# The B·du products of a Mamba scan: two VectorE instructions of 512 columns made into one of 1024, the B row read twice by a broadcast

## The chip, the cores and the metric

One core of a Trainium2 chip runs the whole kernel. The metric is the device time of one execution in microseconds (us). The kernel before was timed three times; its median is 502.92 us (501.48 to 504.22).

## What is computed

A hybrid block on inputs of 2 sequences by 1024 positions by 128 features: a Mamba layer, a small feed-forward net, attention, and the feed-forward net again, with a normalisation ahead of each. The change lies in the selective scan of the Mamba layer. Cut to what matters:

```python
# u, delta: (B, L, 256); Bm, Cm: (B, L, 16); A: (256, 16)
def step(h, inp):
    d_t, B_t, C_t, u_t = inp
    dA = jnp.exp(d_t[..., None] * A)
    h = dA * h + (d_t * u_t)[..., None] * B_t[:, None, :]
    y = jnp.einsum('ben,bn->be', h, C_t)
    return (h, y)
```

The term that the change touches is `(d_t * u_t) * B_t`: for each of 16 states, the product of delta·u (called `du`) with one row of B.

## The kernel before

The 256 channels lie on 128 partitions in two halves (`EH = 2`, index `h`), and time runs along the free dimension in chunks of 512 columns (`CH`). So there are four passes `q` (2 sequences of 2 chunks), and each pass goes through 16 states. One state is a small pipeline over all engines:

- PE spreads the B row of a state over the 128 partitions with a selector matmul into one PSUM bank (`b_row`, bank `BB`, L1208).
- ACT writes the decay `exp(delta·a)` of each half to its own PSUM bank (`decays`, L624).
- DVE multiplies the B row with `du` of each half into a slot of `dbu` (`drive`, L884) and then runs one scan for each half (`scan`, L898), which reads the decay and `dbu` and writes a slot of `hs`.
- POOL multiplies `hs` with the C row (`products`, L470), and PE sums these products over the states in PSUM (`y_sum`, L1214).

`dbu`, `hs` and `prod` have four slots, that is two states. Each engine has its program written out by hand, and engines meet by counting semaphores: `B_ready` (a B row is in PSUM), `dbu_ready` (a product is made), `dA_ready` (a decay is made), `h_ready` (a scan is done), `prod_ready` and others. The order on DVE comes from

```python
def scan_state(q, i, r):
    if not (isinstance(i, int) and i * NPT + r == NST - 1):
        drive(q, i + (r + 1) // NPT, (r + 1) % NPT)
    scan(q, i, r)
```

so the drive of state n+1 stands ahead of the two scans of state n, and right behind the two scans of state n-1, unless other work stands between. That other work is placed by hand: in the first two passes the table `BESIDE` lists it by state (norms, `du` and `b3` of later chunks); in the last two, attention runs beside the scan, and in each group of four states DVE makes a row maximum (L977, L979) after the second, an addition (L991) after the third, and a reciprocal (L985) after the fourth. The drive of state n+1 writes the slots that the scans of state n-1 have read, and so waits for `h_ready`. On a pass's first state, `first_drive` (which stands behind the last scans of the pass before) writes slots read two states earlier.

Of the kernel before, what the change touches and what calls it, by code (L numbers as in the profile page):

```python
# [13 lines left out]
ALU = mybir.AluOpType  # L14
# [5 lines left out]
P = 128  # L20
BATCH, SEQ, D = 2, 1024, 128
TILES = SEQ // P
E, NST, RANK, KCONV = 256, 16, 64, 4
EH = E // P
F = 512
FC = F // P
CH = 512
# [3 lines left out]
SLOTS = 4  # L31
STEPS = NST * EH
NPT = 4
# [14 lines left out]
DA, BB, YY, SIDE = 0, 2, 3, 5  # L48
# [99 lines left out]
def build(nc, hidden, norm_w, w_in, conv_w, w_x, w_dt, b_dt, a_log, d_param, w_out,  # L148
          w_q, w_k, w_v, w1, b1, phases, q_real, q_imag, w2, b2, out):
    with ExitStack() as ctx:  # L150
        def sb(name, shape, dt=F32):
            return ctx.enter_context(nc.sbuf_tensor(name, shape, dt))

        def sem(name):
            return ctx.enter_context(nc.semaphore(name))
# [54 lines left out]
        du = sb("du", [P, BATCH, EH, SEQ])  # L210
# [5 lines left out]
        dbu = sb("dbu", [P, SLOTS, CH])  # L216
# [28 lines left out]
        ps = ctx.enter_context(nc.psum_tensor("ps", [P, 8, CH], F32))  # L245
# [35 lines left out]
        B_ready = sem("B_ready")  # L281
        dbu_ready = sem("dbu_ready")
        h_ready = sem("h_ready")
# [42 lines left out]
        def is0(v):  # L326
            return isinstance(v, int) and v == 0
# [455 lines left out]
        def _(dve):  # L783
            chain = Chain(dve, dve_chain)
            v_ = nc.vector
# [90 lines left out]
            def drive(q, i, r):  # L876

                b, c = q // NCH, q % NCH
                for h in range(EH):
                    if h == 0:  # L880
                        dve.wait_ge(B_ready, i * NPT + (q * NST + r + 1))
                    if not (q == 0 and is0(i) and r < 2):
                        dve.wait_ge(h_ready, i * (2 * NPT) + (q * STEPS + 2 * r + h + 1 - SLOTS))
                    v_.tensor_tensor(dbu[:, (2 * r + h) % SLOTS, :], ps[:, BB, :], du[:, b, h, c * CH:(c + 1) * CH], ALU.mult)\  # L884
                        .then_inc(dbu_ready, 1)

            def scan(q, i, r):

# [12 lines left out]
            def first_drive(q):  # L901
                dve.wait_ge(du_ready, q + 1)
                drive(q, 0, 0)
# [6 lines that stand above are left out]
# [95 lines left out]
            kk, r = trig[:, 2, :], trig[:, 3, :]  # L1005
# [457 lines left out]
```

## Time and profile before

| | |
|---|---|
| median of 3 runs | 502.92 us (501.48 to 504.22) |
| the profiled execution's own time | 503.81 us |
| its span, first to last instruction | 502.0 us |
| mean granted TensorE clock | 0.92 |
| busy: PE, DVE, ACT, POOL | 387.6, 386.4, 257.9, 240.2 us |

The time of the profiled execution is the span and some 1.8 us around it. The shares of busy time are means over stages: the four scan passes lie between about 45 and 197 us and between 239 and 371 us of the span; the feed-forward nets and the second sequence's attention fill the rest.

### The profile page before, as it was taken

What the parts mean: (1) busy time and instruction counts of PE and PEld (TensorE: products, weight loads), DVE (VectorE), ACT (ScalarE), POOL (GpSimd) and SP (SyncE); (2) the same over time, 40 slices, a digit from 0 to 9 for tenths busy, and PEclk for the clock granted to TensorE, in tenths of its full rate; (3) what the DMA queues carried; (4) which work ended last, traced back from release to release, by engine and by line L of the source; (5) the groups of instructions that cost most, each with busy time, mean ns of one, the idle gap of its engine ahead of it and who ended that gap; (6) DMA issues with size and microseconds to landing.
All of it is one profiled execution on the core that took longest, in us unless ns stands there. A gap on an engine that the chain in (4) does not pass through costs nothing. (4 is left out here: it accounts for less than half of the span.)

```text
span 502.0 us, 4868 instructions
## 1 busy us (share of the span) xinstructions
PE 387.6 (77%) x1408; PEld 217.6 (43%) x1408; DVE 386.4 (77%) x666; ACT 257.9 (51%) x443; POOL 240.2 (48%) x251
## 2 busy tenths in 40 slices
PE   0392996698799886586697896988768886799875
PEld 0130442243344322463244452644345665477654
DVE  4825998998759998563899999999956987255556
ACT  2025556844257667361655653555435884434463
POOL 3700775375436779305366665566834542200340
PEclk9995898889799979885999998999978998999979
DMA  7004300432001322000021121000000000000001
GB/s 216 19 4 166 132 37 3 134 118 84 0 1 35 136 84 84 4 0 1 2 84 61 66 84 42 1 1 0 3 0 0 1 21 22 1 0 2 1 0 42
DMA packets 15723, 21.22 MB, mean 42 GB/s; under 512 B 2000, under 2 KB 6928, under 8 KB 15696
## 3 DMA queue, kind: packets, MB, share of 16 engines
q1 hardware_dynamic: 15696, 20.90, 12.6%
q8 instruction: 11, 0.18, 0.2%
q14 instruction: 16, 0.13, 0.1%
HBM read 19.72 MB, written 1.18 MB: 42 GB/s over the span
## 5 line engine op out<-in xcount | busy, mean ns | idle before, releaser
L470 POOL TENSOR_TENSOR prod<-hs,c_all 128x512 f32<-128x512 f32 x128 | 163.8, 1301 | 119.7 <-DVE hs L898 72.4
L1214 PE MATMUL ps<-prod,ident 128*128 128x512 f32 x256 | 132.2, 639 | 7.9 <-DVE y L917 4.4
L624 ACT ACTIVATE ps<-delta,a_sb 128x512 f32<-128x512 f32 x128 | 88.3, 693 | 84.4 <-DVE hs L898 82.8
L884 DVE TENSOR_TENSOR dbu<-ps,du 128x512 f32<-128x512 f32 x128 | 81.8, 681 | 18.1 <-PE ps L1208 18.0
L898 DVE TENSOR_TENSOR_SCAN hs<-ps,state,dbu 128x512 f32<-128x512 f32 x64 | 78.3, 1266 | 6.0 <-issue 6.0
L898 DVE TENSOR_TENSOR_SCAN hs<-ps,dbu 128x512 f32<-128x512 f32 x64 | 74.5, 1208 | 1.9 <-DVE dbu L884 1.9
L1214 PEld LDWEIGHTS ps<-prod,ident 128*128 128x128 f32 x256 | 50.6, 202 | 57.6 <-issue 36.1
L425 POOL TENSOR_TENSOR rstd<-var_eps,minus_half 128x4 f32<-128x4 f32 (+1 forms) x16 | 19.5, 1221 | 98.1 <-DVE var_eps L802 97.0
L1208 PE MATMUL ps<-b,bsel 96*128 96x512 bf16 x64 | 25.8, 402 | 42.8 <-DVE dbu L884 36.0
L1267 PE MATMUL ps<-xnT,w_sb 128*128 128x512 f32 x64 | 39.5, 714 | 8.6 <-DVE y L917 4.1
L1275 PEld LDWEIGHTS ps<-w_sb,u 128*128 128x128 f32 x256 | 35.8, 208 | 19.6 <-DVE u L948 12.3
L1275 PE MATMUL ps<-w_sb,u 128*128 128x128 f32 x256 | 38.2, 297 | 7.7 <-DVE u L948 7.7
L942 DVE SCALAR_TENSOR_TENSOR u<-delta,coef,ps 128x512 f32<-128x512 f32 x32 | 23.8, 745 | 19.4 <-ACT delta L657 18.9
L1328 PEld LDWEIGHTS ps<-ebuf,delta 128*128 128x128 f32 x256 | 32.5, 200 | 11.5 <-issue 11.5
L1208 PEld LDWEIGHTS ps<-b,bsel 96*128 96x128 bf16 x64 | 6.2, 97 | 72.0 <-DVE dbu L884 60.1
L1328 PE MATMUL ps<-ebuf,delta 128*128 128x128 f32 x256 | 33.1, 285 | 4.1 <-DVE rinv L985 2.1
L934 DVE SCALAR_TENSOR_TENSOR ebuf<-s2buf,sbuf_ 128x512 f32<-128x512 f32 x32 | 26.9, 842 | 7.3 <-ACT s2buf L653 7.3
L1173 PE MATMUL ps<-xnT,wconv 128*128 128x512 f32 x64 | 32.1, 635 | 0.0
L558 ACT COPY xnT<-ps 128x512 f32<-128x512 f32 x16 | 9.3, 587 | 42.7 <-PE ps L1151 28.7
L977 DVE TENSOR_REDUCE mx<-ps 128x1 f32<-128x1024 f32 x16 | 19.4, 1214 | 13.7 <-PE ps L1306 13.7
L676 ACT ACTIVATE zs<-ps,negm 128x1024 f32<-128x1024 f32 x16 | 17.9, 1120 | 21.9 <-DVE negm L979 21.9
L648 ACT ACTIVATE sbuf_<-ps,b_turns 128x512 f32<-128x512 f32 x32 | 21.8, 681 | 13.1 <-PE ps L1267 12.9
(120 smaller groups left out, 519.3 us busy)
## 6 DMA issues: line engine op xcount, KB each, us to landing
c_all<-c_scratch SPq DMA_DIRECT2D x32, 512.0 KB, 3.6
x_tok<-ttn_a_hidden_states_dram SPq DMA_DIRECT2D x2, 512.0 KB, 4.1
out_dram<-x_tok SPq DMA_DIRECT2D x4, 256.0 KB, 2.3
convw_sb<-in_L_attn_a_conv_w_dram SPq DMA_DIRECT2D x1, 512.0 KB, 3.5
w_sb<-in_L_ffn_W_dram SPq DMA_DIRECT2D x2, 256.0 KB, 3.7
win_sb<-in_L_attn_a_W_in_dram SPq DMA_DIRECT2D x1, 256.0 KB, 3.9
wout_sb<-in_L_attn_a_W_out_dram SPq DMA_DIRECT2D x1, 128.0 KB, 2.9
c_scratch<-xdb SPq DMA_DIRECT2D x4, 32.0 KB, 1.6
```

The costliest lines, as they stand in the source:

```text
L470: g.tensor_tensor(prod[:, sl, :], hs[:, sl, :], c_row, ALU.mult).then_inc(prod_ready, 1)
L624: s.activation(ps[:, DA + h, :], delta[:, b, h, c * CH:(c + 1) * CH], ACT.Exp, scale=a_sb[:, h, bass.ds(i * NPT + r, 1)]).then_inc(dA_read ...
L884: v_.tensor_tensor(dbu[:, (2 * r + h) % SLOTS, :], ps[:, BB, :], du[:, b, h, c * CH:(c + 1) * CH], ALU.mult)\
L898: v_.tensor_tensor_scan(hs[:, sl, :], ps[:, DA + h, :], dbu[:, sl, :], initial, ALU.mult, ALU.add)\
L934: v_.scalar_tensor_tensor(part[:, sl, :], whole[:, sl, :], ROUND, turn[:, sl, :], ALU.subtract, ALU.subtract)\
L942: v_.scalar_tensor_tensor(act_sb[:, sl, :], sn[:, sl, :], coef[:, f:f + 1], ps[:, UP[(U - units[0]) % 3], :], ALU.mult, ALU.add)\
L1173: ins = mm(ps[:, bank, :], wconv_v[:, tap, h, :], xnT[:, b, tap + c * CH:tap + (c + 1) * CH], start=(tap == 0), stop=(tap == KCONV - 1))
L1208: mm(ps[:, BB, :], flat(bsel[:, bass.ds(i * NPT + r, 1), :]), b3[:, b, c * CH:(c + 1) * CH], start=True, stop=True).then_inc(B_ready, 1)
L1214: mm(ps[:, YY + h, :], ident[:, :], prod[:, (2 * r + h) % SLOTS, :], start=is0(i) and r == 0, stop=True, skip_group_check=True).then_inc(y ...
L1267: mm(ps[:, UP[(U - units[0]) % 3], :], w1_v[:, U % FC, :], xT_of(b)[:, cols(h)], start=True, stop=True).then_inc(hid_in_psum, 1)
L1275: ins = mm(ps[:, SUM[g_ % 2], i * D:(i + 1) * D], act_sb[:, U % SLOTS, i * P:(i + 1) * P], w2_sb[:, f, :], start=(f == 0 and i == 0), stop ...
L1328: ins = mm(ps[:, bank, 0:D], pT[:, par, i, :], vt[:, i, :], start=(i == 0), stop=(i == TILES - 1))
```

## The change

`drive` makes the products of both halves with one `tensor_tensor` of 128x1024. Its first operand is the B row in PSUM, read once for each half by a broadcast (a stride of zero over `h`); its second is `du` of both halves. It writes two neighbouring slots and adds 2 to `dbu_ready` at its end. It waits for `B_ready`, and for `h_ready` up to the scan of the second half of state n-1, where before the first of the two products waited for the first half's scan and the second for the second half's.

```diff
             def drive(q, i, r):
 
                 b, c = q // NCH, q % NCH
-                for h in range(EH):
-                    if h == 0:
-                        dve.wait_ge(B_ready, i * NPT + (q * NST + r + 1))
-                    if not (q == 0 and is0(i) and r < 2):
-                        dve.wait_ge(h_ready, i * (2 * NPT) + (q * STEPS + 2 * r + h + 1 - SLOTS))
-                    v_.tensor_tensor(dbu[:, (2 * r + h) % SLOTS, :], ps[:, BB, :], du[:, b, h, c * CH:(c + 1) * CH], ALU.mult)\
-                        .then_inc(dbu_ready, 1)
+                dve.wait_ge(B_ready, i * NPT + (q * NST + r + 1))
+                if not (q == 0 and is0(i) and r < 2):
+                    dve.wait_ge(h_ready, i * (2 * NPT) + (q * STEPS + 2 * r + EH - SLOTS))
+                sl = 2 * r % SLOTS
+                b_both = ps[:, BB, :].unsqueeze(1).to_broadcast([P, EH, CH])
+                v_.tensor_tensor(dbu[:, sl:sl + EH, :], b_both, du[:, b, :, c * CH:(c + 1) * CH], ALU.mult).then_inc(dbu_ready, EH)
```

No instruction changes its place against another. The written order of DVE in the third pass (first sequence done, attention beside the scan), before; the scans stand as L898, `hs<-ps,dbu`, and the names in brackets are the semaphores that the instruction waits for:

```order
L884 TENSOR_TENSOR dbu<-ps,du 128x512 [waits h_ready,B_ready]
L884 TENSOR_TENSOR dbu<-ps,du 128x512 [waits h_ready]
L898 SCALAR_TENSOR_TENSOR hs<-ps,dbu 128x512 [waits prod_ready,dA_ready,dbu_ready] x2
L985 RECIPROCAL rinv<-rsum 128x1 [waits probs_ready]
L884 TENSOR_TENSOR dbu<-ps,du 128x512 [waits h_ready,B_ready]
L884 TENSOR_TENSOR dbu<-ps,du 128x512 [waits h_ready]
L898 SCALAR_TENSOR_TENSOR hs<-ps,dbu 128x512 [waits prod_ready,dA_ready,dbu_ready] x2
L884 TENSOR_TENSOR dbu<-ps,du 128x512 [waits h_ready,B_ready]
L884 TENSOR_TENSOR dbu<-ps,du 128x512 [waits h_ready]
L898 SCALAR_TENSOR_TENSOR hs<-ps,dbu 128x512 [waits prod_ready,dA_ready,dbu_ready] x2
```

The same place in the changed kernel, whose lines behind L884 are smaller by one:

```order
L884 TENSOR_TENSOR dbu<-ps,du 128x1024 [waits h_ready,B_ready]
L897 SCALAR_TENSOR_TENSOR hs<-ps,dbu 128x512 [waits prod_ready,dA_ready,dbu_ready] x2
L984 RECIPROCAL rinv<-rsum 128x1 [waits probs_ready]
L884 TENSOR_TENSOR dbu<-ps,du 128x1024 [waits h_ready,B_ready]
L897 SCALAR_TENSOR_TENSOR hs<-ps,dbu 128x512 [waits prod_ready,dA_ready,dbu_ready] x2
L884 TENSOR_TENSOR dbu<-ps,du 128x1024 [waits h_ready,B_ready]
L897 SCALAR_TENSOR_TENSOR hs<-ps,dbu 128x512 [waits prod_ready,dA_ready,dbu_ready] x2
```

Two products have become one everywhere, and the wait for `h_ready` that stood at the second product, with a product between it and the scans, now stands at the instruction right behind the scans or behind what lies between.

DVE has other places, the same in both kernels, where an instruction waits for two semaphores of which one is set by the instruction just ahead of it. One is the statistics of a normalisation behind the second pass (`dve_chain` is set by the BN_STATS ahead, `xn_ready` by POOL), shown with its neighbours as before has them:

```order
L795 BN_STATS stats<-x_tok 128x6 [waits dve_chain]
L795 BN_STATS stats<-x_tok 128x6 x3
L799 BN_AGGR mv<-stats 128x2 [waits dve_chain,xn_ready]
L799 BN_AGGR mv<-stats 128x2 x3
L802 TENSOR_SCALAR var_eps<-mv 128x4 [waits dve_chain]
L942 SCALAR_TENSOR_TENSOR u<-delta,coef,ps 128x512 [waits sin_ready]
```

Nothing moved there.

## Rows read from the trace of the kernel before

**Rows 1.** Busy time of each engine in the two scan stretches.

```profile
45.00:197.00 152.00, 128.57 (x297) 53.98 (x297) 133.74 (x186) 87.35 (x149) 92.36 (x75) 0.89 0.21 73
239.00:371.00 132.00, 107.79 (x400) 57.04 (x399) 129.30 (x179) 69.27 (x135) 84.22 (x80) 0.99 0.10 33
```

**Rows 2.** DVE's costliest groups by line and shape.

```profile
L884 DVE TENSOR_TENSOR dbu<-ps,du 128x512 f32<-128x512 f32 x128 | 81.8, 681 | 18.1 <-PE ps L1208 18.0
L898 DVE TENSOR_TENSOR_SCAN hs<-ps,state,dbu 128x512 f32<-128x512 f32 x64 | 78.3, 1266 | 6.0 <-issue 6.0
L898 DVE TENSOR_TENSOR_SCAN hs<-ps,dbu 128x512 f32<-128x512 f32 x64 | 74.5, 1208 | 1.9 <-DVE dbu L884 1.9
```

**Rows 3.** DVE's waits: line, waited for, us in all, times, longest.

```profile
DVE dbu L884 <- PE ps L1208: 18.0, 10, 6.8
DVE hs L898 <- issue: 6.0, 2, 4.4
```

**Rows 4.** Timeline of DVE in the third pass: start us, us, instruction, count.

```profile
253.63 1.26 DVE L884 TENSOR_TENSOR dbu<-ps,du 128x512 f32<-128x512 f32 x2
254.81 2.33 DVE L898 TENSOR_TENSOR_SCAN hs<-ps,dbu 128x512 f32<-128x512 f32 x2
257.05 0.14 DVE L985 RECIPROCAL rinv<-rsum 128x1 f32<-128x1 f32 x1
257.11 1.27 DVE L884 TENSOR_TENSOR dbu<-ps,du 128x512 f32<-128x512 f32 x2
258.29 2.33 DVE L898 TENSOR_TENSOR_SCAN hs<-ps,dbu 128x512 f32<-128x512 f32 x2
```

**Rows 5.** Timeline of DVE: first and last of two kinds of drive.

```profile
50.64 1.26 DVE L884 TENSOR_TENSOR dbu<-ps,du 128x512 f32<-128x512 f32 x2
...
340.29 1.26 DVE L884 TENSOR_TENSOR dbu<-ps,du 128x512 f32<-128x512 f32 x2
...
352.57 1.27 DVE L884 TENSOR_TENSOR dbu<-ps,du 128x512 f32<-128x512 f32 x2
```

**Rows 6.** Timeline of DVE, windows that end inside a pair: single instructions.

```profile
259.42 1.20 DVE L898 TENSOR_TENSOR_SCAN hs<-ps,dbu 128x512 f32<-128x512 f32 x1
260.53 0.67 DVE L884 TENSOR_TENSOR dbu<-ps,du 128x512 f32<-128x512 f32 x1
...
261.12 0.69 DVE L884 TENSOR_TENSOR dbu<-ps,du 128x512 f32<-128x512 f32 x1
```

**Rows 7.** Timeline of DVE behind the second pass, at the second normalisation's statistics.

```profile
205.86 0.87 DVE L795 BATCH_NORM_STATS2 stats<-x_tok 128x6 f32<-128x128 f32 x4
206.83 0.38 DVE L799 BATCH_NORM_AGGREGATE mv<-stats 128x2 f32<-128x6 f32 x4
207.25 0.17 DVE L802 TENSOR_SCALAR var_eps<-mv 128x4 f32<-128x4 f32 x1
207.32 0.74 DVE L942 SCALAR_TENSOR_TENSOR u<-delta,coef,ps 128x512 f32<-128x512 f32 x1
```

**Rows 8.** Lines L883 and L320: waits issued alone; ns min/median/max.

```profile
L883 DVEq EVENT_SEMAPHORE  x62: 21/21/6882, 49.6 to 362.4; - x62
L320 DVEq EVENT_SEMAPHORE  x11: 21/21/21, 206.8 to 475.3; - x11
```

**Rows 9.** Lines L869 and L977: DVE instructions of 1024 columns; ns min/median/max.

```profile
L869 DVE TENSOR_TENSOR du<-delta,u x2: 1226/1332/1437, 42.4 to 98.9; 128x1024 f32<-128x1024 f32 x2
L977 DVE TENSOR_REDUCE mx<-ps x16: 1193/1216/1225, 248.9 to 463.8; 128x1 f32<-128x1024 f32 x16
```

**Rows 10.** Timeline of DVE: instructions that waited for another engine.

```profile
80.55 2.34 DVE L898 TENSOR_TENSOR_SCAN hs<-ps,dbu 128x512 f32<-128x512 f32 x2 [0.52 <-DVE dbu L884]
87.58 1.29 DVE L884 TENSOR_TENSOR dbu<-ps,du 128x512 f32<-128x512 f32 x2 [1.26 <-PE ps L1208]
120.76 1.29 DVE L884 TENSOR_TENSOR dbu<-ps,du 128x512 f32<-128x512 f32 x2 [2.31 <-PE ps L1208]
145.12 1.29 DVE L884 TENSOR_TENSOR dbu<-ps,du 128x512 f32<-128x512 f32 x2 [0.86 <-PE ps L1208]
246.62 2.34 DVE L898 TENSOR_TENSOR_SCAN hs<-ps,dbu 128x512 f32<-128x512 f32 x2 [0.94 <-DVE dbu L884]
```

## The prediction

> **What bounds the kernel now.** I began with the busy time of the engines in the two scan stretches, where every changed instruction lies [rows 1]: DVE is busy for 133.74 of 152 us and for 129.30 of 132 us, PE for 128.57 and 107.79, ACT and POOL for less. So DVE sets the pace of the second stretch almost alone and of the first for the most part. The groups by line then show what fills DVE there [rows 2]: 128 products of 681 ns and 128 scans of 1208 or 1266 ns. Its waits show where it does not set the pace [rows 3]: products waited for PE's B row 10 times, 18.0 us in all, and scans twice for 6.0 us.
>
> The timeline of the third pass [rows 4] shows the rhythm, and it holds the number that the durations hide. A pair of products starts at 253.63, the scans at 254.81, 1.18 us later, though two products of 0.68 would take 1.36: on DVE an instruction starts before the end that is given for the one ahead. Taken singly [rows 6], a scan ends at 259.42 + 1.20 = 260.62 and the product behind it starts at 260.53, 0.09 ahead of that; it shows 0.67, and the next product starts at 261.12, 0.08 before its end. I take 0.085 us as this overlap. It is there although the first product waits for the first half's scan and the second for the second half's: each of these has another instruction between it and the waiter, so it is long done.
>
> **What is removed.** One product of 512 columns in each of 64 states, in exchange for 512 more columns in the other. The price of 1024 columns comes from two lines of before [rows 9]: a row maximum over 1024 PSUM columns takes 1.225 at most and 1.193 at least, a product of two SBUF operands of 128x2x512 takes 1.226 in one case. A scan or product that starts in the shadow of the one ahead shows some 0.02 less or more in the same way (0.67 against 0.69 in rows 6). So I take 1.20 for a merged product in the shadow and 1.225 for one that starts from standstill. From its start to the next start that is 1.20 - 0.085 = 1.115, or 1.225 - 0.085 = 1.14. Against the pair's 1.18 the merger saves 0.065 us where nothing else changes: the fixed cost of an instruction that is not already hidden by the overlap.
>
> The Trainium skill, page "VectorE: DVE Perf Modes", section on the TRN2 errata, states for an fp32 product (N+151)/0.96 ns, which is 691 ns for 512 columns and 1224 for 1024; the trace agrees with both durations, 0.69 and 1.226 [rows 6, 9]. By that rule taken as the time on the engine, an estimate from the page, each merger would save 158 ns and 64 of them 10.1 us; the trace's start-to-start time says less than half of it.
>
> **What is added.** The drive now waits for the second half's scan. Where this is the instruction directly ahead on DVE, the overlap is lost and a release is added. The trace shows such a case in three steps [rows 7]. L942, which waits for nothing on DVE, starts at 207.32 where the instruction ahead ends at 207.42. L802, whose one wait is set by the instruction ahead, starts 0.04 behind its end (206.83 + 0.38 = 207.21, then 207.25). L799, which waits for two semaphores, starts 0.10 behind (205.86 + 0.87 = 206.73, then 206.83): there one wait is issued as an instruction of its own (L320, [rows 8]). The drive is of the last kind: it has two waits, and the trace has the one for `h_ready` as an instruction of its own 62 times (L883, [rows 8]), once for each drive but the two that need none. So I take 0.10. Bounds are 0.04, if the wait came to ride on the product itself, and -0.085, if a wait on the instruction ahead cost nothing.
>
> From the end of the scans to the start of the next instruction, the pair now needs -0.085 + 1.18 = 1.095; the merged product needs 0.10 + 1.14 = 1.24. Such a drive loses 0.145 us.
>
> Queued behind the waiting drive are the two scans of its state, and for those ACT's decays, POOL's products and the state copies wait. They come later by just this and need no term of their own. PE's next B row waits for the drive's end too, but it is wanted only after two scans of 2.33 us [rows 4], which cover its 0.15 later release.
>
> **How many of each.** I went through the 64 drives in DVE's timeline.
> - Directly behind scans: 21, from 50.64 to 340.29 [rows 5].
> - Behind scans and only a reciprocal of 0.14: 6, from 257.11 to 352.57 [rows 4, 5]. There the pair starts 0.03 before the scans end (254.81 + 2.33 = 257.14), and the wait moves that to 0.10: from 1.15 to 1.24, a loss of 0.09.
> - The other 37 have a longer instruction, another drive or no such wait ahead of them, so the scan is long done: a gain of 0.065.
>
> Not all of this reaches the end. Where DVE waits next for PE or ACT on work that does not hang on the drive, its gain or loss is hidden by that wait [rows 10]: the scans at 80.55 and 246.62 wait although their products are long made (for ACT, still at tables and copies); the drives at 87.58, 120.76 and 145.12 wait for B rows that stand in PE's queue behind convolutions. Going back from each such wait to where the other engine last waited for DVE, I put 5 of the direct drives and 9 of the others under such cover. If that cover went, they would add 5 x 0.145 - 9 x 0.065 = 0.14 us, so little hangs on where I drew the line.
>
> **The sum.** 16 direct drives x 0.145 = +2.32; 6 behind a reciprocal x 0.09 = +0.54; 28 others x 0.065 = -1.82. Together +1.0 us. The profiled execution took 503.8 us, 0.9 over the median of 502.9; its sum gives 504.8, and on the median 503.9. Within 0.5%, or 2.5 us, a measurement of this kernel cannot tell a change from none; this is well inside.
>
> **The rivals.**
> *The wait costs nothing.* The Trainium skill, "VectorE: DVE Perf Modes", section "The DRAIN you can't avoid", says that a semaphore after each Vector instruction costs nothing over one after the last. As a mechanism of this kernel: the merged product starts 0.085 before the scan's end as now, every drive under no cover gains 0.065, and 50 x 0.065 = 3.2 us give 499.7. Against it stand the three gaps of rows 7, -0.10, 0.04 and 0.10, in one place within 2 us. I give it 0.10.
> *The durations add up as they read.* If the overlap were a matter of the records alone, a merger would save 2 x 0.681 - 1.225 = 0.137, and 50 of them 6.9 us: 496. Against it, scans and pairs in rows 4 follow at the start-to-start times with no room. 0.03.
> *The wait costs 0.04.* Then a direct drive loses 0.085 and one behind a reciprocal 0.03: 1.36 + 0.18 - 1.82 = -0.3 us, 502.6, the same within the bound. For it: one wait would have to move onto the product; against it: L883's 62 rows. 0.13.
> *The merged product is slower than 1.225*, and the kernel ends slower than before. Its place is the reading of a PSUM row twice, or of `du` in two pieces, beside POOL at the same SBUF. One of the two products of 1024 columns in before took 1.437 instead of 1.226 [rows 9]; 0.21 on each of 50 drives is 10.5 us, 514.4 with the sum. It decides from 0.03 us for each drive, as 50 x 0.03 = 1.5 lifts the sum to 2.5 us. Against it: that product has both operands in SBUF; the 128 products with one operand in PSUM show 0.68 on the mean and 0.67 to 0.69 where I looked singly [rows 2, 6], beside a POOL that is busy for 176.6 of the 284 us (92.36 + 84.22 of 152 + 132, [rows 1]). And the 1.226 shows that two pieces of 512 run at full rate. No row shows a stride of zero. 0.14, which holds also a smaller excess.
>
> **How the numbers follow.** My forecast has 0.60. It and the 0.04 rival make no difference that can be measured, save for a part of 0.09 in which clock and queue order on PE and ACT carry the result past 2.5 us, two thirds of it upward, as the sum is already at +1.0. So: faster 0.10 + 0.03 + 0.03 = 0.16, same 0.60 + 0.13 - 0.09 = 0.64, slower 0.14 + 0.06 = 0.20. The range reaches down to the free wait, 499.7, and up to an excess of 0.05 us for each of 50 drives, 506.4; it leaves out the low rival and the larger part of the high one.
>
> **What would show it.** Right: one product group of 64 with a mean of about 1.21 to 1.22 us; the wait for `h_ready` of a direct drive ending after the scans, with a gap of 0.10 behind them; 1.24 from the scans' end to the next start; the third pass (239 to 302) longer by a few tenths of a us, the others changed still less. Wrong: drives that start before the scans end (the free wait); a mean above 1.25 (the slower product); more or longer waits for L1208, which would mean that the later end of the drive reaches PE.

## The result, and the profile after

The changed kernel takes 504.17 us (median of 20 runs, 499.66 to 506.11), the kernel before 502.16 us (20 runs, 496.08 to 505.81). The ratio is 1.0072, with a 95% interval of 1.0036 to 1.0108: slower, by 2.0 us between the medians and by 1.8 to 5.4 us by the interval. The ratios, here and below, are of the runs within 1.5% of each kernel's fastest, which leaves out 8 of the 20 runs of before here, 9 of its 23 in the first four experiments, 7 of its 17 where the merger is undone and none in the last two, so that they lie above the ratio of the medians wherever runs of before are left out (1.0040 here).

The profiled execution of the changed kernel has a span of 500.2 us, below the 502.0 of before, at a mean granted clock of 0.934 against 0.920. Over the 20 runs of the changed kernel the time falls, on the mean, by 2.0 us for each 0.01 of that clock (506.06 at 0.920, 499.66 at 0.950), and five runs at the same 0.934 lie between 501.94 and 504.60. So whole spans of single executions can't be compared here; stretches in which DVE sets the pace can.

The drives of the changed kernel as a group:

```profile
L884 DVE TENSOR_TENSOR dbu<-ps,du 128x1024 f32<-128x1024 f32 x64 | 78.2, 1222 | 21.8 <-PE ps L1207 18.4
```

Against [rows 2], the products fell from 81.8 to 78.2 us of busy time, the scans stayed (78.3 and 74.4 us), and the idle time ahead of the products grew by 3.7 us. Busy time fell and the kernel became slower. DVE's waits for other engines hardly changed from [rows 3]:

```profile
DVE dbu L884 <- PE ps L1207: 18.4, 10, 6.7
DVE hs L897 <- ACT ps L624: 7.0, 4, 4.4
```

So the new idle time is DVE's waiting for itself. The timeline of DVE in the third pass shows it, at the place of [rows 4]:

```profile
251.91 0.15 DVE L978 TENSOR_SCALAR negm<-mx 128x1 f32<-128x1 f32 x1
252.02 1.23 DVE L884 TENSOR_TENSOR dbu<-ps,du 128x1024 f32<-128x1024 f32 x1
253.16 2.33 DVE L897 TENSOR_TENSOR_SCAN hs<-ps,dbu 128x512 f32<-128x512 f32 x2
255.62 1.22 DVE L884 TENSOR_TENSOR dbu<-ps,du 128x1024 f32<-128x1024 f32 x1
256.76 2.33 DVE L897 TENSOR_TENSOR_SCAN hs<-ps,dbu 128x512 f32<-128x512 f32 x2
...
259.22 1.23 DVE L884 TENSOR_TENSOR dbu<-ps,du 128x1024 f32<-128x1024 f32 x1
```

The scans that began at 253.16 end at 255.49, and the drive starts at 255.62: 0.133 us behind (all 21 of this kind that wait for nothing else show 0.133 or 0.134), where before it started 0.085 ahead. From there to the next start it takes 1.14, as forecast, so the scans' end to the next start is 1.274 against 1.093. Behind the reciprocal, which is left out of these rows, the drive starts 0.134 behind the scans too. And behind L978, where no wait for a scan binds, it starts 0.045 before the end of the instruction ahead, where before it started 0.075 ahead.

A stretch of the third pass, from the start of its first row maximum (L977 or L976) to the end of its last scan, holds 14 states with DVE hardly ever waiting for another engine; it takes 53.14 us before and 53.93 after (one trace each). I use it as a yardstick below; in four kernels whose DVE rhythm is that of before it reads 53.13 to 53.15.

### The profile page after: what moved, and what is told of

It reads as the page before. It is cut to its first block and busy times, and to the rows that moved or that the text cites. A ratio compares the mean times of both kernels' runs of the same rounds, so it can differ in the third digit from the quotient of the medians.

```text
span 500.2 us, 4809 instructions
## 1 busy us (share of the span) xinstructions
PE 383.8 (77%) x1408; PEld 214.5 (43%) x1408; DVE 384.0 (77%) x602; ACT 257.2 (51%) x443; POOL 240.3 (48%) x251
## 5 line engine op out<-in xcount | busy, mean ns | idle before, releaser
L884 DVE TENSOR_TENSOR dbu<-ps,du 128x1024 f32<-128x1024 f32 x64 | 78.2, 1222 | 21.8 <-PE ps L1207 18.4
L897 DVE TENSOR_TENSOR_SCAN hs<-ps,state,dbu 128x512 f32<-128x512 f32 x64 | 78.3, 1265 | 5.8 <-ACT ps L624 5.8
L897 DVE TENSOR_TENSOR_SCAN hs<-ps,dbu 128x512 f32<-128x512 f32 x64 | 74.4, 1205 | 1.6 <-ACT ps L624 1.2
L1266 PE MATMUL ps<-xnT,w_sb 128*128 128x512 f32 x64 | 37.5, 681 | 7.9 <-DVE y L916 3.4
L1207 PEld LDWEIGHTS ps<-b,bsel 96*128 96x128 bf16 x64 | 6.2, 97 | 75.6 <-DVE dbu L884 63.5
L1327 PEld LDWEIGHTS ps<-ebuf,delta 128*128 128x128 f32 x256 | 30.8, 192 | 11.5 <-issue 11.5
L1327 PE MATMUL ps<-ebuf,delta 128*128 128x128 f32 x256 | 31.4, 276 | 4.1 <-DVE rinv L984 2.1
L976 DVE TENSOR_REDUCE mx<-ps 128x1 f32<-128x1024 f32 x16 | 19.4, 1212 | 13.9 <-PE ps L1305 13.9
L933 DVE SCALAR_TENSOR_TENSOR ebuf<-s2buf,sbuf_ 128x512 f32<-128x512 f32 x32 | 25.2, 787 | 6.0 <-ACT s2buf L653 6.0
```

Source lines behind the costliest of these rows:

```text
L884: v_.tensor_tensor(dbu[:, sl:sl + EH, :], b_both, du[:, b, :, c * CH:(c + 1) * CH], ALU.mult).then_inc(dbu_ready, EH)
L897: v_.tensor_tensor_scan(hs[:, sl, :], ps[:, DA + h, :], dbu[:, sl, :], initial, ALU.mult, ALU.add)\
L933: v_.scalar_tensor_tensor(part[:, sl, :], whole[:, sl, :], ROUND, turn[:, sl, :], ALU.subtract, ALU.subtract)\
L1207: mm(ps[:, BB, :], flat(bsel[:, bass.ds(i * NPT + r, 1), :]), b3[:, b, c * CH:(c + 1) * CH], start=True, stop=True).then_inc(B_ready, 1)
L1266: mm(ps[:, UP[(U - units[0]) % 3], :], w1_v[:, U % FC, :], xT_of(b)[:, cols(h)], start=True, stop=True).then_inc(hid_in_psum, 1)
L1327: ins = mm(ps[:, bank, 0:D], pT[:, par, i, :], vt[:, i, :], start=(i == 0), stop=(i == TILES - 1))
```

## The experiments

**The wait taken away, the merger kept.** Three pairs of slots; the third lies in `convw_sb`, read for the last time ahead of the passes.

```diff
+            def dbu_of(k):
+                pair = k // EH % 3
+                return dbu[:, EH * pair:EH * pair + EH, :] if pair < 2 else convw_sb[:, :].rearrange("p (a t) -> p a t", t=CH)
...
-                if not (q == 0 and is0(i) and r < 2):
-                    dve.wait_ge(h_ready, i * (2 * NPT) + (q * STEPS + 2 * r + EH - SLOTS))
+                if k >= 6:
+                    dve.wait_ge(h_ready, k + EH - 6)
```

> The merged product with three pairs of slots for the B-du products instead of two (the third pair lies in the space of the convolution weights, which are no longer read then), so that a drive waits for the scans of the state before last and never for the instruction just ahead of it. Theory A (the new wait on the scan directly ahead is the loss, and the merger itself saves a little): the gap behind the scans falls from 0.133 us to about -0.085, from the scans' end to the next start 1.03 to 1.06 us instead of 1.274; the third pass (start of its first drive to start of the next pass's) falls from 63.5 us to about 61.9 (8 drives by 0.2), below the 62.8 of before; time 0.993 to 0.997 of before. Rival B (the merged instruction is itself slow to begin, by its broadcast or its two rows): the gap stays near 0.1 and the third pass near 63.5; time as the changed kernel, 1.004 to 1.007.

Ratio 1.0001 (0.9963 to 1.0039); the medians of all runs are 501.20 us here and 503.93 for the kernel before. Its timeline:

```profile
254.34 2.33 DVE L901 TENSOR_TENSOR_SCAN hs<-ps,dbu 128x512 f32<-128x512 f32 x2
256.58 1.20 DVE L888 TENSOR_TENSOR dbu<-ps,du 128x1024 f32<-128x1024 f32 x1
257.70 2.33 DVE L901 TENSOR_TENSOR_SCAN hs<-ps,convw_sb 128x512 f32<-128x512 f32 x2
```

The scans end at 256.67 and the drive starts 0.09 ahead; next start 1.12 later. The yardstick falls to 52.42 us, below before. The whole third pass did not fall: 64.7 us from first drive to first drive, as ACT's copies came late by PE at its start, a wait of 3.7 us that stands once. By the medians the time is 0.5% below before's, by the ratio equal to it: that it is lower is not shown. Shown is that the wait for the scan is gone, and with it the later start behind the scans.

**The wait alone, nothing merged.** Before, with the first product waiting for the second half's scan.

```diff
-                        dve.wait_ge(h_ready, i * (2 * NPT) + (q * STEPS + 2 * r + h + 1 - SLOTS))
+                        dve.wait_ge(h_ready, i * (2 * NPT) + (q * STEPS + 2 * r + EH - SLOTS))
```

> The kernel before, two products of 512 columns, but the first product already waits for the scan of the second half, the instruction directly ahead; nothing is merged. Theory A: the first product starts 0.10 to 0.133 us behind the scans instead of 0.085 before their end, and the pair then needs about 1.30 to 1.34 us from the scans' end to the next start (before 1.093); the third pass grows from 62.8 to about 64.4 us (8 drives by 0.2); time 1.007 to 1.010 of before. If the gap is 0.10, the other 0.03 of the changed kernel belong to the merged instruction; if 0.133, to the wait on a scan. Rival B: the wait costs nothing, the third pass stays at 62.8 and the time at 1.000.

Ratio 1.0108 (1.0056 to 1.0161; 6 runs, median 506.41 against 503.93); yardstick 54.46 us, third pass 64.1.

```profile
254.61 2.33 DVE L898 TENSOR_TENSOR_SCAN hs<-ps,dbu 128x512 f32<-128x512 f32 x2
257.04 1.29 DVE L884 TENSOR_TENSOR dbu<-ps,du 128x512 f32<-128x512 f32 x2
258.25 2.33 DVE L898 TENSOR_TENSOR_SCAN hs<-ps,dbu 128x512 f32<-128x512 f32 x2
```

The gap is 257.04 - 256.94 = 0.10 (0.104 in the records), and the pair needs 1.31 from the scans' end, where before it needed 1.09. The wait alone lengthens the yardstick by 1.32 us, more than the whole change (0.79): the merger gives part of it back. The gap is 0.03 shorter than in the changed kernel, so that part belongs to something else in the merged instruction.

**The two waits in the other order.** The code of the changed kernel with the `h_ready` wait written first.

```diff
-                dve.wait_ge(B_ready, i * NPT + (q * NST + r + 1))
                 if not (q == 0 and is0(i) and r < 2):
                     dve.wait_ge(h_ready, i * (2 * NPT) + (q * STEPS + 2 * r + EH - SLOTS))
+                dve.wait_ge(B_ready, i * NPT + (q * NST + r + 1))
```

> The changed kernel with its two waits written in the other order, so that the one for the scans rides on the product and the one for the B row is issued alone ahead of it. Theory A: the gap behind the scans falls from 0.133 to between 0.03 and 0.07 us, as where one wait is set by the instruction ahead (0.034); the third pass from 63.5 to 62.7 to 63.0 us; time 0.5 to 2 us less than the changed kernel, 1.000 to 1.004 of before. Rival B: the order of the waits is of no account, gap 0.133, third pass 63.5, time as the changed kernel.

Ratio 1.0028 (0.9984 to 1.0071), yardstick 53.63 us: the gap fell, but only to 0.09 (the scans end at 254.28), not to the 0.03 to 0.07 expected. The edit did not do what was meant: in the records both waits still stand in one instruction issued alone, now with `B_ready` first, and the product carries none. The reason shows further below, with the count.

```profile
251.95 2.33 DVE L897 TENSOR_TENSOR_SCAN hs<-ps,dbu 128x512 f32<-128x512 f32 x2
254.37 1.23 DVE L884 TENSOR_TENSOR dbu<-ps,du 128x1024 f32<-128x1024 f32 x1
```

**The drive between the two scans.**

```diff
-                if not (isinstance(i, int) and i * NPT + r == NST - 1):
-                    drive(q, i + (r + 1) // NPT, (r + 1) % NPT)
-                scan(q, i, r)
+                scan(q, i, r, (0,))
+                if not (isinstance(i, int) and i * NPT + r == NST - 1):
+                    drive(q, i + (r + 1) // NPT, (r + 1) % NPT)
+                scan(q, i, r, (1,))
```

> The changed kernel with the merged product written between the two scans of a state instead of ahead of both: the scan of the first half then stands between the drive and the scan for which it waits, with the four slots as they are. Theory A: the drive starts 0.085 us before the end of the instruction ahead, as does the scan behind it; one state takes the third pass to about 61.9 us, and the time to 0.993 to 0.997 of before, unless a decay or product of another engine is now late (then waits of L897 for ACT show). Rival B: a gap near 0.1 ahead of each drive wherever it stands, third pass near 63.5, time as the changed kernel.

The drives did start 0.08 before the end of the instruction ahead, 59 of 61, and yet the ratio is 1.0343 (1.0295 to 1.0391). Theory A had this only as its reservation, that a decay could now be late. The scans do wait, for 32.4 us in all against 6.0 before ([rows 3]); the view puts it down to no engine ("issue"):

```profile
DVE hs L897 <- issue: 32.4, 13, 6.6
```

One of them, 2.40 us in the third pass, with ACT beside DVE:

```profile
274.48 0.59 ACT L683 COPY delta<-ps 128x512 f32<-128x512 f32 x1 [3.23 <-PE ps L1317]
...
275.44 0.71 ACT L624 ACTIVATE ps<-delta,a_sb 128x512 f32<-128x512 f32 x1
...
276.23 1.22 DVE L897 TENSOR_TENSOR_SCAN hs<-ps,dbu 128x512 f32<-128x512 f32 x1 [2.40 <-issue]
```

The scan starts 0.08 behind the end of the decay that ACT could begin only behind two copies (L683 and L686), of which the first had waited for PE. In the order of before, the drive ahead of both scans would give that decay 1.1 us more. That this is the cause in all 13 cases is read from the trace, not tested; the exposed waits are measured.

**Where do the 0.03 us come from?** Three kernels with the two products and waits of before change only the form of the operands, to 256 columns twice. Their products are not those that the block asks for, and each ran once (504.78, 505.83 and 506.04 us), so only the rhythm of their traces is used.

```diff
-                    v_.tensor_tensor(dbu[:, (2 * r + h) % SLOTS, :], ps[:, BB, :], du[:, b, h, c * CH:(c + 1) * CH], ALU.mult)\
+                    b_twice = ps[:, BB, 0:CH // 2].unsqueeze(1).to_broadcast([P, 2, CH // 2])   # a broadcast
+                    v_.tensor_tensor(dbu_two, b_twice, du_two, ALU.mult)
...
+                    lo = c * CH + h * (CH // 2)                                                   # two pieces
+                    v_.tensor_tensor(two(dbu[:, (2 * r + h) % SLOTS, :]), two(ps[:, BB, :]), du[:, b, :, lo:lo + CH // 2], ALU.mult)
...
+                    v_.tensor_tensor(two(dbu[:, (2 * r + h) % SLOTS, :]), b_twice, du[:, b, :, lo:lo + CH // 2], ALU.mult)  # both
```

> The kernel before with two products of 512 columns and its own waits, but each reads the first 256 columns of the B row twice by a broadcast (so the second 256 columns of the products are made with the wrong part of the row; the amount of work is the same). In the changed kernel the merged product starts 0.03 us later than a single one in the same place: 0.133 against 0.104 us behind the scans, and 0.045 instead of 0.075 before the end of the short L979. If the broadcast is what delays it, this kernel shows 0.045 behind L979 too, and a pair whose two starts are further apart; if it is not, 0.075 as before, and the third pass stays at 62.8 us from first drive to first drive.

> The kernel before with two products of 512 columns and its own waits, without a broadcast, but each reads du in two pieces of 256 columns, one from either channel half, as the merged product reads two pieces of 512 (so half of each product stands in the wrong slot; the amount of work is the same). If operands in two pieces are what delays the merged product, its start behind L979 moves from 0.075 to 0.045 us before the end of L979; if the delay belongs to the broadcast alone it stays at 0.075.

> The kernel before with two products of 512 columns and its own waits, each a half-width copy of the merged one: 256 columns of the B row read twice by a broadcast, and du in two pieces of 256, one from either channel half (so half of each product stands in the wrong slot; the amount of work is the same). Neither a broadcast alone nor two pieces alone moved the start behind L979 (0.075 before its end in both). If the delay of 0.03 us needs both in one instruction, this kernel shows 0.045 there; if it stays at 0.075, the form of the operands is not the cause, and what is left is the instruction's length of 1024 columns or its count of 2.

All three start 0.072 to 0.076 before the end of the row maximum's scaling, with the yardstick at 53.13, 53.13 and 53.15 us: the form costs nothing. The two rows are of the kernel with both forms, where the scaling ends at 252.37.

```profile
252.22 0.15 DVE L983 TENSOR_SCALAR negm<-mx 128x1 f32<-128x1 f32 x1
252.30 1.29 DVE L888 TENSOR_TENSOR dbu<-ps,du 128x512 f32<-128x512 f32 x2
```

What is left is the length of 1024 columns or the count. The merged product adds 2 to `dbu_ready`; the next kernel changes only this, to 1, with halved counts at its waiters:

```diff
-                v_.tensor_tensor(dbu[:, sl:sl + EH, :], b_both, du[:, b, :, c * CH:(c + 1) * CH], ALU.mult).then_inc(dbu_ready, EH)
+                v_.tensor_tensor(dbu[:, sl:sl + EH, :], b_both, du[:, b, :, c * CH:(c + 1) * CH], ALU.mult).then_inc(dbu_ready, 1)
...
-                    dve.wait_ge(dbu_ready, k + (h + 1))
+                    dve.wait_ge(dbu_ready, k // EH + 1)
```

> The changed kernel with the merged product adding 1 instead of 2 to dbu_ready, and the scans and B rows waiting for half the counts. If the count of 2 delays the start or the release, the gap behind the scans falls from 0.133 to 0.104 us and the start behind the short L978 moves from 0.045 to 0.075 before its end; the stretch from the first row maximum to the last scan of the third pass would fall from 53.9 to about 53.7 us. If not, all three stay.

All as expected of the count: 0.104 behind the scans (which end at 256.14 in the rows), 0.074 before the end of L978, yardstick 53.61 us. The length is the same, so it is not the cause. (One run, 504.19 us, too few to compare.)

```profile
253.81 2.33 DVE L897 TENSOR_TENSOR_SCAN hs<-ps,dbu 128x512 f32<-128x512 f32 x2
256.24 1.23 DVE L884 TENSOR_TENSOR dbu<-ps,du 128x1024 f32<-128x1024 f32 x1
```

The wait that is issued alone explains it. The rows of that line in the changed kernel and then with the count of 1 (ns min/median/max):

```profile
L881 DVEq EVENT_SEMAPHORE  x62: 49/50/3496, 51.6 to 365.4; - x62
```

```profile
L881 DVEq EVENT_SEMAPHORE  x62: 21/21/7144, 51.1 to 367.0; - x62
```

In the records the instruction of 50 ns waits for both `h_ready` and `B_ready`, and the product, which adds its 2, carries no wait; the one of 21 ns waits for `h_ready` alone, and the product carries the other, as before ([rows 8], L883).

**The merger undone where a scan stands right ahead.** 31 drives get their two products back: the 27 that the prediction counts directly behind scans or a reciprocal, and four behind scans that wait longer for PE's B row.

```diff
+                if (q, i * NPT + r) in BEHIND_A_SCAN:
+                    for h in range(EH):
...
+                    return
```

> The changed kernel with the merger undone in the 31 drives that stand right behind a scan, or behind a scan and a reciprocal only: these have the two products and waits of before, the other 33 the merged one. Theory A (the loss is the wait, in those drives alone): behind the scans the gap is -0.085 again and the pair needs 1.09 us; the merged ones keep 0.03 to 0.065 us less than the pair; from the first row maximum to the last scan the third pass takes about 52.9 us (before 53.1, the changed kernel 53.9), and the time is 0 to 2 us under before, 0.996 to 1.000. Rival B (merged products are slow wherever they stand): this stretch takes 53.4 us or more and the time lies between before and the changed kernel.

The yardstick is 52.86 us, as theory A expected; rival B, with 53.4 or more, fell. The time, ratio 0.9999 (0.9949 to 1.0048), is too coarse to show more than that nothing large is lost.

**Both causes taken away together.** Three pairs of slots with the count of 1, and four slots with the other order of waits and the count of 1 (the diffs are those above).

> The kernel with three pairs of slots, and besides the merged product adds 1 to dbu_ready instead of 2, with the scans and B rows waiting for half the counts: neither the wait for the scan directly ahead nor the later start by the count of 2 is left. Theory A now says that all 64 mergers save 0.06 us: no start behind L897 later than 0.08 before its end, 0.075 instead of 0.045 before the end behind the row maximum's scaling, and 52.3 us from the first row maximum to the last scan of the third pass (three pairs of slots alone 52.4, before 53.1). Time 1 to 3 us under before at a like clock, 0.994 to 0.999. Rival: mergers save nothing where nothing waits; 53.1 us and 1.000.

Ratio 0.9958 (0.9927 to 0.9989), median 501.33 against 504.10; yardstick 52.29 us against 53.14 before. Where nothing waits, the merger saves.

> The changed kernel with four slots as it is, its two waits in the other order and the count of 1: the wait for the scan then rides on the product itself. Theory A: the gap behind the scans is 0.034 us (0.133 in the changed kernel, 0.091 with the order alone, 0.104 with the count alone), and the stretch from the first row maximum to the last scan of the third pass takes 53.1 us (before 53.1, the changed kernel 53.9); time equal to before within 0.3%, 0.997 to 1.003. Rival: the order adds nothing to the count, gap 0.104 and 53.6 us, time 1.002 to 1.005.

Ratio 0.9948 (0.9919 to 0.9976), median 501.36; yardstick 53.10 us, as before's. With the count of 1 the wait for the scan rides on the product and the gap is 0.034 (the scans end at 254.12):

```profile
251.79 2.33 DVE L897 TENSOR_TENSOR_SCAN hs<-ps,dbu 128x512 f32<-128x512 f32 x2
254.15 1.23 DVE L884 TENSOR_TENSOR dbu<-ps,du 128x1024 f32<-128x1024 f32 x1
```

The time came out better than the yardstick says and than I expected (0.997 to 1.003): its four scan passes are together only 0.3 us shorter than before's (280.5 against 280.8 us), so most of the 2.7 us between the medians lies outside what I changed. A mean granted clock of 0.931 over its runs against 0.927 would make some 0.9 us, an estimate by the 2.0 us for each 0.01 above; the cause of the rest stays open. What is shown is that the loss of the changed kernel is gone, not that this kernel beats before.

## Why the prediction was right or wrong

- The time, 504.17, lies near the 503.9 forecast and in the range. That it lies so near is in part luck: 503.9 was reckoned from a median of 3 runs of before, 502.92, and over 20 runs that is 502.16. The direction of the sum was right; its size, +1.0 us, is half of the 2.0 between the medians and under the 1.8 to 5.4 us of the interval. Whether the change is one that can be measured is not settled: I gave 0.64 to a change that can't be told from none, within 2.5 us; the medians lie within that, the middle of the interval, 3.6 us, beyond it.
- The merged product: forecast 1.225 from standstill, 1.14 to the next start; measured 1.225 and 1.14. The rival of a slower product fell: its mean is 1.222, and a broadcast or two pieces cost nothing.
- The step that failed is the release behind the scan, "So I take 0.10". The row it rests on, [rows 7], was the right row: without the count of 2 the gap is 0.104. I had priced the count of 2 at nothing and not named it. It takes the product's own wait away, and so the gap is 0.133, the loss of a direct drive 0.18 instead of 0.145, of one behind a reciprocal 0.125 (1.275 against 1.15) instead of 0.09, and the gain of the eight drives behind a row maximum 0.035 instead of 0.065.
- These sizes can be tested on the yardstick, which holds 4 direct drives, 3 behind a reciprocal, 4 behind a row maximum and 2 others: 4 x 0.18 + 3 x 0.125 - 4 x 0.035 - 2 x 0.062 = +0.83 us, where it grew by 0.79. The prediction's sizes give 4 x 0.145 + 3 x 0.09 - 6 x 0.065 = +0.46.
- The whole sum with these sizes: 16 x 0.18 + 6 x 0.125 - 8 x 0.035 - 20 x 0.062 = 2.88 + 0.75 - 0.28 - 1.24 = +2.1 us. From first drive to the end of the last scan, the four passes of the two traces grew by 0.70, 0.57, 0.73 and 0.30 us, 2.3 together. That agrees, but waits for other engines differ from trace to trace in all of these passes, and the medians, 2.0 apart by 20 runs each, are too coarse: that I had counted drives and cover rightly is not shown drive by drive.
- The rival by which the wait costs nothing fell with the wait alone: each direct drive starts 0.19 us later, and the yardstick grows by 1.32 us. The Trainium skill, "VectorE: DVE Perf Modes", section "The DRAIN you can't avoid", reports no extra cost of a semaphore after each of eight copies. For a wait on the instruction directly ahead the measurement here decides otherwise, as starts move from 0.085 before an end to 0.034, 0.091, 0.104 or 0.133 behind it.
- The rival of 0.04 asked for the wait to ride on the product. In the changed kernel none does; with the other order and the count of 1 it does, and the gap is 0.034. The rival of durations that add up gave 0.137 us a merger; from start to start a merger saves 0.04 to 0.06.
- The Trainium skill, "VectorE: DVE Perf Modes", section on the TRN2 errata, has a formula for fp32 `tensor_tensor` by which 1024 columns take 1224 ns; the mean of 64 here is 1222. Taken as the price of the merger it says too much, 158 ns: the start-to-start saving is 0.06 us at most, since the fixed part is mostly covered by the instruction ahead.
- "What would show it" named a gap of 0.10 and a third pass longer by a few tenths, the others by still less: the third grew from 62.8 to 63.5, and the first by 0.70 as well.

## What to carry to other kernels

On an engine that is the bound, two instructions made into one save only what their overlap did not hide already (here 0.06 of 0.68 us), while a wait on the instruction just ahead costs two to four times that (0.12 to 0.22 us); so look first at what the merged instruction waits for and what stands between. If such a wait must stay, let it ride on the instruction itself, and let that add 1 to its semaphore. More slots take the wait away altogether.

## What the runs showed of the hardware

- On DVE the start of an instruction against the end given for the one ahead: -0.085 us without a wait on it, 0.034 with one wait that rides on it, 0.104 with that wait issued alone ahead of it. When the instruction adds 2 to its semaphore, both its waits are issued alone, and the start is 0.133 behind the end, or 0.091 with the two waits in the other order.
- A product of 1024 columns that reads a PSUM row twice by a broadcast takes 1.222 us on the mean, like other instructions of 1024 columns ([rows 9]).
- Over 20 runs of the changed kernel the mean granted TensorE clock lay between 0.920 and 0.951, and the time was lower by some 2.0 us for each 0.01, as much as the whole change; a stretch bound by DVE repeats within 0.02 us (53.13 to 53.15 in four kernels).
